# Copies out of PSUM in a selective-scan phase: from ScalarE to VectorE

## The diff under test

`keep_du` (PSUM to `duT`) and `keep_y` (PSUM to `yT`), 128x512 f32 each, four of each per pass, move from ScalarE's list to VectorE's, behind the scan of the unit that new tables give; the operation becomes `tensor_copy`. What waits for them is unchanged.

```diff
-    DUT_ACT = ({56: 0, 59: 1, 1: 2, 7: 3}, {53: 0, 56: 1, 4: 2, 5: 3})
-    YT_ACT = {38: 0, 39: 1, 6: 2, 8: 3}
+    DUT_DVE = ({53: 0, 55: 1, 0: 2, 3: 3}, {51: 0, 53: 1, 1: 2, 3: 3})
+    YT_DVE = {36: 0, 37: 1, 4: 2, 6: 3}
...
         def _(act):
-            act.sem_inc(s_ye, NT)
...
-            def keep_du(H, g, t, bank):
-                act.wait_ge(s_tr, H * NI + t + 1)
-                S(duT[:, turned(g, t // NT), :, t % NT * P:t % NT * P + P], bank[:, :].rearrange("p (q d) -> p q d", q=NQ), ACT.Copy).then_inc(s_dt, 1)
...
-            def keep_y(H, t):
-                act.wait_ge(s_y, H * NM + t // NT * NG + NG - NT + t % NT + 1 + OFF)
-                act.wait_ge(s_yb, H * NI + t + 1)
-                S(yT[:, t % NT, :], ps_y[:, t % NT, :], ACT.Copy).then_inc(s_ye, 1)
...
         def _(dve):
             dve.sem_inc(s_sc, OFF)
+            dve.sem_inc(s_ye, NT)
...
+            def keep_du(H, g, t, bank):
+                dve.wait_ge(s_tr, H * NI + t + 1)
+                V.tensor_copy(duT[:, turned(g, t // NT), :, t % NT * P:t % NT * P + P], bank[:, :].rearrange("p (q d) -> p q d", q=NQ)).then_inc(s_dt, 1)
+
+            def keep_y(H, t):
+                dve.wait_ge(s_y, H * NM + t // NT * NG + NG - NT + t % NT + 1 + OFF)
+                dve.wait_ge(s_yb, H * NI + t + 1)
+                V.tensor_copy(yT[:, t % NT, :], ps_y[:, t % NT, :]).then_inc(s_ye, 1)
...
                         scan(bt, H, g, hf, m)
+                        t = YT_DVE.get(m, -1)
+                        if 0 <= t < NT:
+                            keep_y(H, t)
+                        elif t >= NT and not start:
+                            keep_y(H - 1, t)
                         t = GATE_DVE.get(m, -1)
...
                             diagonals(c + 1, 1 - hf)
+                        t = DUT_DVE[g].get(m, -1)
+                        if t >= NT:
+                            keep_du(H, g, t, ps_b)
+                        elif t >= 0 and not end:
+                            keep_du(H + 1, 1 - g, t, ps_b)
                         if not end:
                             t = DE_DVE[g].get(m, -1)
```

More of the change, by code:

```diff
@@ L2000, in chunk @@
                                     product(H + 1, 1 - g, hf if g == 0 else 1 - hf, 0, s, q)
[L2002 to L2006, removed]
                         n = U_ACT[g].get(m, -1)
@@ L2022, in chunk @@
                               bias=buz[:, KD + g * NI + t:KD + g * NI + t + 1]).then_inc(s_fz, 1)
[L2023 to L2027, removed]
                         r = DT_ACT[g].get(m, -1)
@@ L2061, in _ @@
                 ln_dt(0, t)
-            for t in range(NT):
-                keep_du(0, 0, t, ps_b)
             act.wait_ge(s_bt, 1)
@@ L2069, in _ @@
             chunks(act, chunk)
-            for t in range(NT, NI):
-                keep_y(2 * NCH - 1, t)
         @block.vector
@@ L2197, in _ @@
                 step_input(0, 0, t, 0)
+            for t in range(NT):
+                keep_du(0, 0, t, ps_b)
             chunks(dve, chunk)
             H = 2 * NCH - 1
+            for t in range(NT, NI):
+                keep_y(H, t)
             for t in range(NT, NI):
```

## What the kernel has to compute

```python
u = silu(conv(u))
delta = softplus(dt @ W_dt.T + b_dt)
A = -exp(A_log)
def step(h, ins):
    d_t, B_t, C_t, u_t = ins
    dA = exp(d_t[..., None] * A)
    h = dA * h + (d_t * u_t)[..., None] * B_t[:, None, :]
    y_t = einsum('bds,bs->bd', h, C_t)
    return h, y_t
y = y + u * D
y = y * silu(z)
return einsum('bld,ed->ble', y, W_out)
```

## The kernel as it stood

| | before |
|---|---|
| profiled execution, its own time | 5545.39 us |
| its span | 5543.4 us |
| TensorE busy, 3600 to 4000 us | 352.88 of 400 us |
| VectorE busy, same stretch | 334.85 us |
| ScalarE busy, same stretch | 351.75 us |
| GpSimd busy, same stretch | 342.99 us |
| granted clock of TensorE, same stretch | 0.95 |

### Its profile

One profiled execution on the slowest core, in us unless ns is written; L12 is line 12 of the kernel. 1 busy time (PEld: TensorE's weight loads), 2 busy tenths in 40 slices (PEclk: granted clock), 3 DMA queues, 4 the chain that ended last, 5 costly groups with the idle time before them and its releaser, 6 DMA issues. The chain is left out here.

```text
span 5543.4 us, 99071 instructions
## 1 busy us (share of the span) xinstructions
PE 4761.5 (86%) x27620; PEld 3681.2 (66%) x27620; DVE 3920.1 (71%) x5075; ACT 3819.6 (69%) x7601; POOL 3602.0 (65%) x3203
## 2 busy tenths in 40 slices
PE   7888689997788688898888898888889899888887
PEld 5777477776344367677666776766767667676676
DVE  7777621111554588887887978888788788888887
ACT  5555032221111689898898889889889889988896
POOL 1111021101873478798888888888889889888898
PEclk9999769998799799899999999999999999999999
DMA  1111232212332223223232222232322223222232
GB/s 68 48 48 56 95 43 66 61 52 94 86 102 74 59 72 92 83 85 88 77 92 84 79 91 83 87 90 80 91 76 90 87 81 94 80 87 89 75 94 75
DMA packets 284362, 437.08 MB, mean 79 GB/s; under 512 B 35837, under 2 KB 129917, under 8 KB 283165
## 3 DMA queue, kind: packets, MB, share of 16 engines
q1 hardware_dynamic: 273821, 403.43, 23.4%
q0 software_dynamic: 9984, 27.28, 2.8%
HBM read 377.12 MB, written 53.48 MB: 78 GB/s over the span
## 5 line engine op out<-in xcount | busy, mean ns | idle before, releaser
L1861 POOL TENSOR_TENSOR mb_hC<-mb_h,mb_C 128x512 f32<-128x512 f32 x2048 | 2623.3, 1311 | 513.8 <-PE mb_ps_y L1608 480.7
L1990 ACT ACTIVATE mb_dA<-mb_delta,mb_A 128x512 f32<-128x512 f32 x1664 | 1176.5, 715 | 124.4 <-DVE mb_h L2153 121.4
L1608 PE MATMUL mb_ps_y<-mb_ident,mb_hC 128*128 128x128 f32 x8192 | 1240.4, 279 | 16.3 <-POOL mb_hC L1861 15.7
L1958 ACT ACTIVATE mb_X<-mb_duT,mb_Bt 128x256 f32<-128x256 f32 x2496 | 1161.8, 499 | 0.1
L1589 PE MATMUL mb_ps_d<-mb_ident,mb_X 128*128 128x128 f32 x4992 | 878.9, 287 | 317.7 <-DVE mb_h L2153 268.5
L1589 PEld LDWEIGHTS mb_ps_d<-mb_ident,mb_X 128*128 128x128 f32 x4992 | 615.8, 146 | 747.5 <-DVE mb_h L2153 462.1
L2153 DVE TENSOR_TENSOR_SCAN mb_h<-mb_dA,mb_hl,mb_ps_d 128x512 f32<-128x512 f32 x832 | 1022.0, 1263 | 97.8 <-PE mb_ps_d L1591 64.0
L2153 DVE TENSOR_TENSOR_SCAN mb_h<-mb_dA,mb_ps_d 128x512 f32<-128x512 f32 x832 | 973.1, 1203 | 113.5 <-PE mb_ps_d L1591 89.6
L1608 PEld LDWEIGHTS mb_ps_y<-mb_ident,mb_hC 128*128 128x128 f32 x8192 | 991.4, 145 | 58.5 <-POOL mb_hC L1861 26.0
L1591 PE MATMUL mb_ps_d<-mb_diagB,mb_duT 128*128 128x128 f32 x3328 | 667.3, 283 | 0.0
L1591 PEld LDWEIGHTS mb_ps_d<-mb_diagB,mb_duT 128*128 128x128 f32 x3328 | 526.9, 200 | 0.0
(11 more groups left out here) (252 smaller groups left out, 7282.4 us busy)
## 6 DMA issues: line engine op xcount, KB each, us to landing
mb_C<-mb_BC_dram SPq DMA_DIRECT2D x1024, 256.0 KB, 3.2
ew_w<-in_L_ffn_w_dram SPq DMA_DIRECT2D x16, 1024.0 KB, 7.6
mb_B<-mb_BC_dram SPq DMA_DIRECT2D x48, 256.0 KB, 3.6
y_dram<-ex_o SPq DMA_DIRECT2D x72, 128.0 KB, 1.7
att_x<-in_x_dram SPq DMA_DIRECT2D x8, 1024.0 KB, 5.7
x_dram<-att_x SPq DMA_DIRECT2D x64, 128.0 KB, 1.7
xn_dram<-att_xn SPq DMA_DIRECT2D x64, 128.0 KB, 1.8
gr_x<-x_dram SPq DMA_DIRECT2D x4, 2048.0 KB, 13.5
```

The lines of the kernel that those rows point to most:

```text
L1608: last = T_.matmul(ps_y[:, i, q * P:q * P + P], hC[:, m % RC, q * P:q * P + P], ident[:, :], is_transpose=True, start=False, stop=(s == NS ...
L1861: G(hC[:, m % RC, :], h[:, m % RH, :], Cb[:, s % NC, :], ALU.mult).then_inc(s_hc, 1)
L1958: S(X[:, (g * 2 * NZ + n) % RX, q, :], duT[:, turned(g, p), q, :], ACT.Copy, scale=Bt[:, hf, q, s:s + 1]).then_inc(s_xa, 1)
L1990: S(dA[:, m % RA, :], delta[:, g * NI + t, :], ACT.Exp, scale=A[:, g * NI + t, s:s + 1]).then_inc(s_da, 1)
```

## A guess before measuring

No engine binds everywhere; a ring sets the order: VectorE's scan frees the PSUM buffer TensorE fills next. Net loss 1.0 to 1.7 us per pass, times 32: 32 to 54 us, 33 taken, giving 5580 us, range 5490 to 5640.

## Measured

Change in run time: +1.3%.

The changed kernel takes 5602.39 us (median; 5600.44 to 5611.98), the kernel before, run beside it, 5538.20 us. The ratio is 1.0134, with a 95% interval of 1.0097 to 1.0171: slower by 64 us.

A forecast was written before the change was run, and what follows sets the result against it.

The forecast's parts named there:

- The copies' price: Eight copies per pass leave ScalarE, about 585 ns each; VectorE's nearest work that reads PSUM takes 672 ns.
- Start of a pass: Four copies fall where VectorE's timeline is full but for a 0.96 us wait: 2.7 us lost, 1 us won back.
- Middle of a pass: Two copies fall where scans wait for TensorE anyway: no cost.
- Behind the logarithms: Two copies follow VectorE's 6.9 us idle time, which stays; ScalarE, as short of time there, gives back what VectorE pays.
- The sum: Over the whole kernel, net loss 1.0 to 1.7 us per pass, times 32 passes: 32 to 54 us, 33 taken.
- The strongest way to the other side: ScalarE is later at more places; 4.7 us less per pass, half on the path, saves 75 us: 5472 us.

## Looking back

### Why the prediction was right about the direction and short on the size

The main cause of the loss is that six of the eight copies per pass (64 scans) stand where VectorE already carries the order of the work. Their length is added to the path, and they come later in VectorE's list than they came in ScalarE's, so that what waits for them comes later too; ScalarE's relief there turns into idle time. With only the two copies in the middle of a pass on VectorE the kernel took 5518.23 us, 0.9973 of the time before; with all eight, run beside it, 5602.09 us: the other six cost 84 us. In another set of runs the kernel took 5547.43 us with the four copies at the start of a pass put back on ScalarE, 5576.58 us with the two behind the logarithms put back, and 5596.63 us with all eight on VectorE and two of them a little later. With all eight copies on VectorE cut to 8 of their 512 columns it took 5547.00 us, against 5511.23 us for the kernel before: half of the loss or somewhat more is the copies' length, and their place in the list has a part in the rest.

Point by point (of the two passes that each chunk takes, the second has the logarithms ahead of its last copies, the first ahead of its middle ones):

- *The copies' price.* The prediction priced a copy on VectorE by its gating from PSUM, 672 ns; the copies took 671 to 676 ns. Right. The Trainium skill, "VectorE: DVE Perf Modes", section "The TRN2 errata — SBUF-src ops pay a fixed extra latency per instruction", gives cycle formulas for VectorE and ScalarE instructions that read PSUM and write SBUF; an estimate from them for 512 columns is 658 ns on VectorE and 570 ns on ScalarE. The traces, with up to 676 and with 585 ns, agree within 3%.
- *Start of a pass: "2.7 us lost and 1 us won back".* The loss was right: in one second pass VectorE's busy time there grew by 2.70 us. The win was not: the stretch grew by 2.60 us. This is the first step that failed. The prediction read VectorE's one wait there (0.96 us for ScalarE) as ScalarE being short of time. But what ScalarE needs is a projection that TensorE writes into the PSUM buffer that the copy has to empty first. With the copy on VectorE, TensorE waited 1.80 us for it (not at all before), ScalarE idled 3.19 us for the projection (0.50 us before), and VectorE's own wait was 1.48 us (1.23 us before).
- *Middle of a pass: no cost.* Right for the second passes: VectorE had 3.8 of 20.68 us idle there, and with the copies the stretch took 20.58 us. In the first passes it was better than that, which the prediction had not seen: the first copy falls into VectorE's wait for the logarithms, and the stretch shrank from 26.25 to 25.22 us with these two copies alone on VectorE.
- *Behind the logarithms: "ScalarE gives back what VectorE pays".* This is the second step that failed. In the second pass that stretch grew from 32.10 to 34.82 us: VectorE was busy 1.94 us longer, 1.36 us of it the two copies, and waited 0.78 us more for TensorE. The 6.9 us that VectorE waits for the logarithms stayed 6.9 us, as the prediction said, and ScalarE gave nothing back: with these copies back on ScalarE the stretch took 32.09 us again. Moving them two scans later cut the waits of such copies from 20.2 to 6.2 us in 2400 us of trace and the stretch to 33.84 us, so about a third of this loss was the wait. The whole hardly followed (5596.63 us).
- *The sum.* The prediction took 33 us, about 1 us a pass; measured were 64 us, 2.0 us a pass. The predicted 5580 us is 22 us short, and the time lies within the range of 5490 to 5640 us; slower by over 1%, which came, had a chance of 0.37, within 1% one of 0.40. Errors that cancel have a part in that, and so has luck. With nothing won back at either place, the prediction's own terms would give 2.7 us at the start and 1.3 us behind the logarithms, 4.0 us a pass and near 130 us in all. The second passes did lose about that: 117.4 us on average before, 121.6 us after. The first passes lost nothing: 111.3 us before, 111.0 us after. There the first stretch is 1.2 us longer, but the third 1.0 us and the last 0.6 us shorter. This is the third step that failed: the terms were read from one second pass and counted for all 32.
- *The strongest way to the other side*, that ScalarE is the later engine and the relief saves 75 us, was answered by shortening the copies on VectorE to 8 columns: ScalarE stayed relieved, VectorE paid about 150 ns a copy, and the kernel took 5547.00 us, 0.66% longer than before. The delays from the copies' places were still in it, so this shows that the relief does not outweigh them, and not that it is worth nothing.

The busy shares pointed the wrong way. From 2800 to 5200 us ScalarE was busy 2131.59 and VectorE 2028.17 us, so the change moved work from the busier to the less busy engine. The Trainium skill, "Perfetto Trace Analysis", section "Identifying the Most-Contended Engine", names occupancy as the measure by which to find the bottleneck engine among the Vector, Scalar and GpSimd engines; over the phase as a whole this case does not agree, and the measurement decides. Nor is it enough to take the shares by stretch. At the start of a second pass, of the two engines VectorE is the busier (21.57 of 23.18 us, ScalarE 20.38); but in the last stretch it is ScalarE (28.78 of 32.10 us, VectorE 24.33), and the copies cost 2.72 us there all the same. VectorE's idle time in that stretch is one wait of 6.94 us for the logarithms, and the copies come behind it.

What stays open: with the short copies 36 us of the loss remained. At most 20 us of it are the short copies' own time, and the delay of the projection and the waits behind the logarithms are a part; how it divides was not measured. Nor was it measured why the first passes grew longer when the copies behind the logarithms stood later, or why the passes of the kernel before lose more or less to the clock from one to the next; how much of the averages over first and second passes is the clock's was not separated.

### What to carry to other kernels

Two engines of equal busy share are not equally free. Before moving an operation, look for idle time of the receiving engine at the very place where it would land, and count its full length where none is left (here VectorE was busy 21.57 of 23.18 us; in another stretch it had 7.8 us idle, but ahead of the place). Ask what waits for the moved operation, and whether it will now be done later, behind the receiver's other work. Count nothing for the relief of the other engine unless the rows show that this engine is itself the last to arrive; if it waits for a buffer that the moved operation has to empty, the relief becomes idle time. Do the sum for each kind of pass. Here two of eight copies were worth moving, and the other six cost 84 us.

### What the runs showed of the hardware

The kernel before varies by 48 us over its 24 runs (5506.30 to 5554.25 us), and passes of the same kind differ within one execution. Two first passes of the kernel before, both with scans that start from a constant (us; then PE, PEld, DVE, ACT and POOL busy; then granted clock, DMA share and GB/s):

```profile
3265.54:3373.18 107.64, 99.52 (x681) 80.85 (x679) 94.06 (x95) 100.72 (x211) 99.61 (x79) 1.00 0.30 94
3716.74:3827.98 111.24, 99.42 (x669) 80.67 (x668) 97.67 (x95) 101.50 (x212) 98.86 (x79) 0.97 0.31 93
```

In the short one TensorE's granted clock is 1.00 throughout, the 2.4 GHz level; in the other it falls for some of the time to half, the 1.2 GHz level, and the pass is 3.6 us longer, with the same work to do. All of it is in the last stretch, where the clock is 0.89. How it falls at the logarithms is seen in two stretches of the kernel after:

```profile
3715.50:3723.00 7.50, 0.44 (x4) 0.20 (x2) 2.49 (x3) 7.44 (x11) 4.62 (x4) 0.78 0.46 135
3723.00:3730.30 7.30, 6.51 (x31) 6.11 (x32) 4.98 (x7) 6.49 (x13) 4.83 (x4) 0.52 0.15 36
```

TensorE worked 0.44 of 7.50 us, while VectorE stood waiting for ScalarE's logarithms, and then, with work again, had a clock of 0.52. The Trainium skill, "TensorE: Matmul & The Clock Gate", section "What's actually happening", says that the clock follows how busy TensorE has been; the traces agree as far as that fall goes. So passes of two kernels are best compared where the kind and the clock are alike: in one such second pass the difference was 5.2 us (115.23 and 120.44 us), against 2.0 us a pass over the whole phase, first and second passes together.

And a short copy is nearly free in VectorE's list: 8 columns out of PSUM have rows of 146 to 151 ns, while the next scan started only 0.06 to 0.08 us after the copy did. A copy of all 512 columns has rows of 671 to 676 ns and puts the next scan off by 0.60 us.
